# A two-layer transformer kernel on one core: the feed-forward as one stream of 71 steps a layer, its big weight loads issued from ScalarE's DMA queue

## The chip, the cores and the metric

One core of one Trainium2 chip runs the whole program in one launch. The metric is device time in microseconds (us). TensorE is PE, its weight load PEld, VectorE DVE, ScalarE ACT, GpSimd POOL, SyncE SP; "SPq" and "ACTq" in a row is a DMA issued by that engine.

## The reference, cut to what matters

The input is x (4 x 512 rows of 512, float32) and a context of 4 x 64 rows of 256. Two layers are applied, each an attention and a mixture of experts:

```
x = x + L0_cross_attention(layernorm(x), ctx, mask)      # 16 heads of 128
x = x + L0_ffn(layernorm(x), ...)
x = x + L1_cross_attention(layernorm(x), ctx)            # queries and keys rms-normalised
x = x + L1_ffn(layernorm(x), ...)

def ffn(x):                                               # x: 2048 x 512
    scores = softmax(x @ gate.T)                          # 8 experts
    topk_w, topk_idx = top_k(scores, 2)
    y = sum over the two experts e of w_e * (silu(x @ G_e) * (x @ U_e)) @ D_e     # F = 352
    return y + (silu(x @ Gs) * (x @ Us)) @ Ds             # shared expert, F = 704
```

## The kernel before, in words

Rows are worked in 16 tiles of 128. A layer is three stages, one after the other on all engines: `prep` (products of weights and context, written to DRAM), `attend` (16 tiles, one after the other) and `mixture` (the feed-forward). Every float32 product is three products of a split operand pair (high and low fp32r part), made by `matmul3`, lines 97, 98 and 99; so a weight needs a high part (a copy) and a low part (a subtraction) before PE may use it.

**attend.** PE's order for tile t, written by hand in `step`: scores of tile t+1 in two halves, between them the transposes of t's probabilities (line 655) and of the previous tile's normalised result (`result_transposes`, 675), then the gate products of that previous tile (`gate_products`, 684), the transposes of tile t+2 (619) and the outputs of t. DVE makes the normalised row t_xn (894), copies the logits out of PSUM (899), and SP stores the row to `xn` in DRAM (603). Layer 0 is written as straight-line code; layer 1 also makes queries and runs in a hardware loop.

**mixture.** It is four blocks with a barrier of all engines after each.
1. `route`: DVE makes the softmax, both choices, the rank of every row in its expert and its slot in a sorted array (lines 1145 to 1195, some 43 small operations), while SP loads one half of the shared expert (1689) and ACT (1714) and POOL split it.
2. `blocks` "s": the first shared half over 16 tiles, in a loop of two steps. POOL scatters each row tile twice to its slots in `sorted_rows` (1619, 32 scatters); SP loads row tiles and residuals, stores results, and every second step issues the three loads of one expert's weights:

```
def load_expert(sp, e):          # the L1699, L1701 and L1703 of the rows
    sp.dma_start(gu_e, gu_s)     # 128 x 2816
    sp.dma_start(dn_e[0:2 parts], dn_s)
    sp.dma_start(dn_e[last part], dn_s)
```
3. `blocks` "e": 39 expert blocks of 128 sorted rows. Each step splits the weights of the block to come: ACT the high parts (1460, 1467), POOL two of four low chunks (1637), DVE the others (1540, 1547).
4. `blocks` "f": the second shared half over 16 tiles; POOL gathers each row's two expert results (1625, 32 gathers), DVE weights and adds them (1554, 1557) and the result (1567).

In all three passes a PE step n is: gate and up products of n+1, first of four chunks; transposes of the hidden rows of n (1393); transposes of the rows of n+2 (1366); the other three chunks; the down product of n. The prefixes m0s, m0e and m0f in the rows are layer 0's passes.

Of the kernel before, what the change touches and what calls it, by code (L numbers as in the profile page):

```python
# [17 lines left out]
ALU = mybir.AluOpType  # L18
# [7 lines left out]
P = 128  # L26
# [401 lines left out]
def attend(nc, tag, x, s_x, a_raw, v_raw, s_wqraw, x_in, x_out, xn_out, logits, gate_t, a_d, v_d, mask, ident,  # L428
           s_ident, zero_rows=None):
# [5 lines left out]
    with ExitStack() as ctx:  # L435
# [26 lines left out]
        xT2 = sb("xT2", [P, KC, P])  # L462
        gate_sb = sb("gate", [P, KC, E])
# [62 lines left out]
        s_xt2 = sem("xt2")  # L526
        s_xT2 = sem("xT2")
        s_gatew = sem("gatew")
        s_gate = sem("gate")
        s_logits = sem("logits")  # L530
# [15 lines left out]
        def _(sp):  # L546
# [17 lines left out]
            sp.dma_start(gate_sb[:], gate_t.rearrange("(c p) e -> p c e", p=P)).then_inc(s_gatew, 16)  # L564
# [46 lines left out]
        def _(pe):  # L611
            def transposes(t):

                pe.wait_ge(s_xn, t + 1)
                pe.wait_ge(s_xlo, t + 1)
                if not isinstance(t, int) or t >= 3:
                    pe.wait_ge(s_xT2, t - 2)
# [41 lines left out]
            def outputs(t, j, b):  # L659
                pe.wait_ge(s_plo, t + 2)  # L660
                pe.wait_ge(s_y, t + 1)
                after(pe, s_logits, t)
# [8 lines left out]
            def result_transposes(t):  # L671
                pe.wait_ge(s_xn2, t + 1)

                for c in range(KC):
                    mm = pe.transpose(xt_ps[:, c, :], xn2[:, c * P:(c + 1) * P], ident[:])
                mm.then_inc(s_xt2, 1)

            def gate_products(t):

                pe.wait_ge(s_xT2, t + 1)  # L680
                if isinstance(t, int) and t == 0:
                    pe.wait_ge(s_gatew, 16)
                for c in range(KC):
                    mm = pe.matmul(o_ps[:, 0:E], xT2[:, c, :], gate_sb[:, c, :], start=(c == 0), stop=(c == KC - 1))
                mm.then_inc(s_gate, 1)

            def step(t, j, b, left):

                jn, bn = (j + 1) % TB, b + (j + 1) // TB
                first = isinstance(t, int) and t == 0  # L690
# [5 lines left out]
                if not first:  # L696
                    result_transposes(t - 1)
                if left >= 2:
                    scores(t + 1, jn, bn, 1)
                if not first:  # L700
                    gate_products(t - 1)
# [14 lines left out]
            result_transposes(NT - 1)  # L716
            pe.wait_ge(s_y, NT + 1)
            gate_products(NT - 1)

        @block.scalar  # L720
        def _(act):
# [48 lines left out]
            def result_copy(t):  # L770
                act.wait_ge(s_xt2, t + 1)
                after(act, s_gate, t)
                act.activation(xT2[:], xt_ps[:], ACT.Copy).then_inc(s_xT2, 1)

            def step(t, j, b, left):
# [9 lines left out]
                if not isinstance(t, int) or t > 0:  # L785
                    result_copy(t - 1)
# [29 lines left out]
            result_copy(NT - 1)  # L816

        @block.vector
        def _(dve):
# [67 lines left out]
            def result_norm(t):  # L887
# [4 lines left out]
                after(dve, s_xt2, t)  # L892
# [3 lines left out]

            def keep_logits(t):
                dve.wait_ge(s_gate, t + 1)
                dve.tensor_copy(logits[:, bass.ds(t, 1), :].rearrange("p t e -> p (t e)"), o_ps[:, 0:E]).then_inc(  # L899
                    s_logits, 1)  # L900

            def step(t, j, b, left):
# [8 lines left out]
                if not isinstance(t, int) or t > 0:  # L911
                    keep_logits(t - 1)
# [59 lines left out]
            keep_logits(NT - 1)  # L972
# [86 lines left out]
def route(nc, tag, logits, weight, slot, block_expert, load_weights, split_high, split_low, clear_lap):  # L1059


    with ExitStack() as ctx:
        sb, ps, sem = names(ctx, nc, tag)
        best = sb("best", [P, NT])
        probs = sb("probs", [P, NT, E])
        left = sb("left", [P, NT, E])
        equal = sb("equal", [P, NT, E])
        chosen = sb("chosen", [P, 2, NT, E])
        padded = sb("padded", [P, 2 * NT - 1, E], F32R)
        rank_code = sb("rank_code", [P, E])  # L1070
        earlier = sb("earlier", [P, P])
        ones = sb("ones", [P, P])

        earlier_r = sb("earlier_r", [P, P], F32R)
        ones_r = sb("ones_r", [P, P], F32R)
        zeros = sb("zeros", [P, NT - 1, E])
        taken_f = sb("taken_f", [P, E])
        taken = sb("taken", [P, E], F32R)
        s_taken = sem("taken")
        count = sb("count", [P, E])  # L1080
        count_i = sb("count_i", [P, E], I32)
        rest = sb("rest", [P, E])
        ends = [sb(f"ends{i}", [P, E]) for i in range(3)]
        row = sb("row", [P, NT, E])
        slot_f = sb("slot_f", [P, 2, NT])
        block_start = sb("block_start", [1, MAX_BLOCKS + 1])
        past = sb("past", [1, MAX_BLOCKS + 1, E])
        expert_f = sb("expert_f", [1, MAX_BLOCKS + 1])
        rank_ps = ps("rank_ps", [P, NT, E])
        count_ps = ps("count_ps", [P, E])  # L1090
        s_const = sem("const")
        s_step = sem("step")
        s_shift = sem("shift")
        s_exp = sem("exp")
        s_either = sem("either")
        s_rank = sem("rank")
        block = ctx.enter_context(nc.Block())

        @block.gpsimd
        def _(pool):  # L1100
# [16 lines left out]
        @block.sync  # L1117
        def _(sp):
            load_weights(sp)
# [84 lines left out]
def blocks(nc, tag, kind, w, src_tile, res_tile, out_tile, count, ident, s_ident, y, s_store, before=None,  # L1204
           early=None, beside=None, raw=None, loaded=None,
           block_expert=None, load_next=None, next_loaded=None, slot=None, scatter_to=None, gather_from=None,
           weight=None):

# [621 lines left out]
```

## Time and profile before

| | us |
|---|---|
| median of 3 runs (lowest, highest) | 2054.29 (2049.94, 2061.73) |
| profiled execution, its own time | 2044.95 |
| its span | 2043.3 |
| PE busy | 1813.2 (89%) |
| DVE busy | 1225.2 (60%) |
| ACT busy | 859.1 (42%) |
| POOL busy | 710.3 (35%) |

The span is first to last instruction of the profiled execution; about 1.7 us lie around it. Busy shares are means over stages with different limits, so each stage has to be read by itself. The stages follow each other without overlap: attend of layer 0 ends at 386.04 us of the span, its mixture at 933.34; the mixture of layer 1 runs from 1500.53 to the end.

### The profile page before, as it was taken

The numbers are of one execution on the slowest core, as the hardware profiler recorded it, in microseconds if no ns is written. First come the engines' busy times: TensorE is split into PE (matmuls) and PEld (weight loads), VectorE is DVE, ScalarE is ACT, GpSimd is POOL, SyncE is SP. The second block draws the span as 40 slices with busy tenths as digits, with TensorE's granted clock in tenths as the row PEclk, the third lists the DMA queues.
The fourth block names the chain that finished last, engine by engine and source line by source line (L and its number), as shares of the span: only waits on it lengthen the run. The fifth ranks groups of instructions, "written<-read, shape, count | busy, mean of one in ns | idle before, by whom it ended". The sixth has DMA issues, their size and how long they took to land. (4 is left out here: it accounts for less than half of the span.)

```text
span 2043.3 us, 32026 instructions
## 1 busy us (share of the span) xinstructions
PE 1813.2 (89%) x9426; PEld 1568.1 (77%) x9426; DVE 1225.2 (60%) x1820; ACT 859.1 (42%) x1382; POOL 710.3 (35%) x488
## 2 busy tenths in 40 slices
PE   7769899498799998995968999999949979999898
PEld 5457777388799997994646888888748869999797
DVE  2267776533488888553646454545443368888655
ACT  1233332121499998220224232323212269999621
POOL 0033332332255554220006343535342235555322
PEclk9979999699899999997999999999969989999999
DMA  8964442288422421567782303030038932232264
GB/s 288 274 212 159 151 140 78 84 291 298 163 81 82 135 82 62 162 199 282 204 229 83 114 31 113 31 113 31 26 105 312 328 112 76 92 131 77 72 196 164
DMA packets 175683, 299.30 MB, mean 146 GB/s; under 512 B 15234, under 2 KB 67074, under 8 KB 173314
## 3 DMA queue, kind: packets, MB, share of 16 engines
q1 hardware_dynamic: 131458, 248.13, 36.1%
q0 software_dynamic: 10368, 33.56, 5.1%
q10 hardware_dynamic: 33792, 16.78, 2.8%
q8 instruction: 35, 0.57, 0.1%
q14 instruction: 30, 0.25, 0.0%
HBM read 183.86 MB, written 114.56 MB: 146 GB/s over the span
## 5 line engine op out<-in xcount | busy, mean ns | idle before, releaser
L1637 POOL TENSOR_TENSOR m_gu_lo<-m0w_gu,m_gu_hi 128x704 fp32r<-128x704 f32 x80 | 145.6, 1821 | 145.5 <-ACT m_gu_hi L1460 145.5
L1637 POOL TENSOR_TENSOR m_gu_lo<-m1w_gu,m_gu_hi 128x704 fp32r<-128x704 f32 x80 | 145.8, 1824 | 143.6 <-ACT m_gu_hi L1460 143.6
L1460 ACT ACTIVATE m_gu_hi<-m0w_gu 128x704 fp32r (+1 forms) x160 | 125.9, 789 | 22.1 <-PE m0e_gu_ps L99 19.1
L1460 ACT ACTIVATE m_gu_hi<-m1w_gu 128x704 fp32r (+1 forms) x160 | 126.0, 789 | 21.5 <-PE m1e_gu_ps L99 17.0
L1540 DVE TENSOR_TENSOR m_gu_lo<-m0w_gu,m_gu_hi 128x704 fp32r<-128x704 f32 x80 | 104.7, 1310 | 31.8 <-ACT m_gu_hi L1460 30.0
L1540 DVE TENSOR_TENSOR m_gu_lo<-m1w_gu,m_gu_hi 128x704 fp32r<-128x704 f32 x80 | 105.0, 1314 | 29.9 <-ACT m_gu_hi L1460 28.3
L1619 POOL DMA_INDIRECT sorted_rows<-m_src,m_slot x64 | 61.8, 965 | 158.9 <-DMA m_src<-xn 135.8
L97 PE MATMUL t_s_ps<-t_a_hi,t_x_hi 128*128 128x512 f32 x256 | 107.0, 418 | 8.6 <-DVE t_a_lo L854 4.5
L97 PE MATMUL t_q_ps<-t_wq_hi,t_x_hi 128*128 128x512 f32 x256 | 102.8, 402 | 6.2 <-ACT t_qsq L734 4.6
L97 PE MATMUL t_o_ps<-t_v_hi,t_p_hi 128*128 128x512 f32 x256 | 105.3, 411 | 1.7 <-DVE logits L899 1.4
L97 PE MATMUL m0e_gu_ps<-m_gu_hi,m0e_xT 128*128 128x352 f32 x312 | 104.6, 335 | 1.6 <-POOL m_gu_lo L1637 1.6
L97 PE MATMUL m1e_gu_ps<-m_gu_hi,m1e_xT 128*128 128x352 f32 x312 | 104.6, 335 | 1.4 <-POOL m_gu_lo L1637 1.4
L99 PE MATMUL t_s_ps<-t_a_hi,t_x_lo 128*128 128x512 f32 x256 | 103.4, 404 | 0.0
L98 PE MATMUL t_s_ps<-t_a_lo,t_x_hi 128*128 128x512 f32 x256 | 103.1, 403 | 0.0
L98 PE MATMUL t_o_ps<-t_v_lo,t_p_hi 128*128 128x512 f32 x256 | 102.7, 401 | 0.0
L99 PE MATMUL t_o_ps<-t_v_hi,t_p_lo 128*128 128x512 f32 x256 | 102.5, 400 | 0.0
L98 PE MATMUL t_q_ps<-t_wq_lo,t_x_hi 128*128 128x512 f32 x256 | 102.4, 400 | 0.0
L99 PE MATMUL t_q_ps<-t_wq_hi,t_x_lo 128*128 128x512 f32 x256 | 102.2, 399 | 0.0
L98 PE MATMUL m0e_gu_ps<-m_gu_lo,m0e_xT 128*128 128x352 f32 x312 | 101.2, 324 | 0.0
L99 PE MATMUL m0e_gu_ps<-m_gu_hi,m0e_xT_lo 128*128 128x352 f32 x312 | 101.2, 324 | 0.0
L98 PE MATMUL m1e_gu_ps<-m_gu_lo,m1e_xT 128*128 128x352 f32 x312 | 101.2, 324 | 0.0
L99 PE MATMUL m1e_gu_ps<-m_gu_hi,m1e_xT_lo 128*128 128x352 f32 x312 | 101.1, 324 | 0.0
(352 smaller groups left out, 5278.4 us busy)
## 6 DMA issues: line engine op xcount, KB each, us to landing
expert_rows<-m_y SPq DMA_DIRECT2D x78, 256.0 KB, 2.0
v<-p_v_st SPq DMA_DIRECT2D x64, 256.0 KB, 4.2
a<-p_a_st ACTq DMA_DIRECT2D x64, 256.0 KB, 5.4
a_raw<-a SPq DMA_DIRECT2D x32, 512.0 KB, 6.3
v_raw<-v SPq DMA_DIRECT2D x32, 512.0 KB, 7.6
m_src<-xn SPq DMA_DIRECT2D x64, 256.0 KB, 4.7
m_res<-x SPq DMA_DIRECT2D x64, 256.0 KB, 3.8
m0w_gu<-in_gu SPq DMA_DIRECT2D x9, 1408.0 KB, 7.6
```

The costliest lines, as they stand in the source:

```text
L97: pe.matmul(out, hi_w, hi_x, start=start, stop=False)
L98: pe.matmul(out, hi_w, lo_x, start=False, stop=False)
L99: return pe.matmul(out, lo_w, hi_x, start=False, stop=stop)
L1460: act.activation(gu_hi[:, c], gu_raw(e, c), ACT.Copy).then_inc(s_guhi, 1)
L1540: dve.tensor_tensor(gu_lo[:, c], gu_raw(e, c), gu_hi[:, c].bitcast(F32), ALU.subtract).then_inc(s_gulo[1], 1)
L1619: pool.indirect_dma_start(out=scatter_to, out_offset=bass.IndirectOffsetOnAxis(ap=slot[:, k, m:m + 1], axis=0), in_=src[:, m % 2], in_offs ...
L1637: pool.tensor_tensor(gu_lo[:, c], gu_raw(e, c), gu_hi[:, c].bitcast(F32), ALU.subtract).then_inc(s_gulo[0], 1)
```

## The change

**In attend** `result_transposes`, `result_copy`, `gate_products` and the copy of the logits go, with the waits on them. The gate's 8 columns are now 4 more columns in each of the shared expert's gate and up tiles (352 becomes 356 in the first 16 steps of the stream), and ACT copies the logits from there.

**route, blocks and mixture** are replaced by one function `feed_forward`: one block a layer, all straight-line code, 71 steps of the same form as before:

| steps | work |
|---|---|
| 0 to 15 | first shared half of tiles 0 to 15, with the gate columns |
| 16 to 25 | second shared half of tiles 0 to 9 (AHEAD = 10) |
| 26 to 64 | the 39 expert blocks |
| 65 to 70 | second shared half of tiles 10 to 15; POOL's 32 gathers; tiles 0 to 9 get their expert rows from DVE (`late_result`) |

The routing chain on DVE is cut into pieces that stand in steps 15 to 18, behind that step's own DVE work; the Exp is ACT's, in step 15; three products for the ranks are PE's, in step 17. POOL scatters all 16 tiles after the slots are known, from 4 staging buffers that SP reloads, then waits for all scatters and loads the sorted rows of steps 26 and 27 itself. The gathers wait for the store of the last expert block. Weights are split in the stream: `fresh(n)` is 0 at step 0, 1 at step 16, and 2 to 41 at steps 26 to 65.

The loads of the weights move from SP to ACT:

```diff
-            def load_expert(sp, e):
-                sp.dma_start(gu_e..., gu_s...).then_inc(s_experts, 16)
...
+        def weights(eng, n):
+            if n == 0:
+                eng.dma_start(w_gu[:, SECOND_SLOT], gu[E + 1]).then_inc(s_second, 16)
+                load_down(eng, SECOND_SLOT, s_second, E + 1)
+            if 2 <= n < 14 and n % 2 == 0:
+                load_expert(eng, n // 2 - 1)
+            if n == 14:
...
+                load_expert(eng, FIRST_SLOT)
+            if n == RANK_STEP + 2:
+                eng.wait_ge(s_dlo, 2 * FC)
+                eng.wait_ge(s_blocks, 1)
+                load_expert(eng, SECOND_SLOT)
...
         def _(act):
+            for n in range(STEPS):
+                v_gu, v_d = fresh(n + 2), fresh(n + 1)
+                weights(act, n)
...
+                hidden_copy(n)
...
         def _(pool):
+            pool.wait_ge(s_slot, 1)
+            for m in range(NT):
+                pool.wait_ge(s_staged[m % STAGED], 16 * (m // STAGED + 1))
+                for k in range(2):
+                    pool.indirect_dma_start(out=sorted_d, ..., in_=staged[:, m % STAGED], ...)
+            for i in range(STAGED):
+                pool.wait_ge(s_scatter[i], 32 * (NT // STAGED))
+            for n in range(STEP_E, STEP_E + 2):
+                pool.dma_start(src[:, n % 2], row_tile(sorted_d, n - STEP_E))
...
         def _(dve):
+                if n == NT - 1:
+                    route_scores()
+                if n == NT:
+                    route_sums()
+                if n == RANK_STEP:
+                    route_slots()
+                if n == RANK_STEP + 1:
+                    route_blocks()
```

The first shared half's weights stay on SP, in four chunks by which the splitting can begin. Where the order moves, at three places:

PE in attend of layer 0, one tile (t_pt_ps are the transposed probabilities, t_xt_ps the transposed rows, t_o_ps the output accumulator); before:

```order
L655 MATMUL t_pt_ps<-all_ident,t_p 128x128 x8
L675 MATMUL t_xt_ps<-all_ident,t_xn 128x128 x4
L97 MATMUL t_s_ps<-t_a_hi,t_x_hi 128x512
```

In the changed kernel the eight transposes (now line 645) stand directly ahead of the scores, and the four gate products of line 684 are gone too.

SP in the loop of pass "s" before, one of its two steps:

```order
L1321 DMA m_src<-xn 128x512
L1699 DMA m0w_gu<-in_gu 128x2816
L1701 DMA m0w_d<-in_dn 128x2x512
L1703 DMA m0w_d<-in_dn 96x512
L1329 DMA x<-m_y 128x512
L1331 DMA m_res<-x 128x512
```

and ACT in the changed kernel, at the beginning of its stream (m_d_hi is a weight's high part, m_hT the transposed hidden rows, m_xT the transposed rows):

```order
L1474 ACTIVATE m_d_hi<-m_w_d 128x512 x3
L1259 DMA m_w_gu<-in_gu 128x2816
L1249 DMA m_w_d<-in_dn 128x2x512
L1250 DMA m_w_d<-in_dn 96x512
L1489 ACTIVATE m_hT<-m_ht_ps 128x384
L1454 ACTIVATE m_xT<-m_xt_ps 128x512
L1478 ACTIVATE m_logits<-m_gu_ps 128x8
L1484 ACTIVATE m_act_gate<-m_gu_ps 128x352
```

The three loads of an expert stood on SP between the loads of row tiles and the store of a result; now they stand on ACT ahead of a step's first copy.

POOL in the changed kernel, from the second half's split to the experts' (m_slot are the slots, m_staged the staging buffers):

```order
L1730 TENSOR_TENSOR m_gu_lo<-m_w_gu,m_gu_hi 128x2x352 x2
L1753 DMA sorted_rows<-m_staged,m_slot 4992x512 x32
L1760 DMA m_src<-sorted_rows 128x512 x2
L1229 TENSOR_LOAD m_block_expert
```

The 32 scatters stood one pair a step beside pass "s", each pair behind its row tile's load; now they stand in one row behind the slots, and the first two loads of sorted rows stand behind them.

## Rows read from the trace of the kernel before

**Rows 1.** Engine windows: stretch, us, busy of PE, PEld, DVE, ACT, POOL, PEclk, DMA share, GB/s.
```profile
386.04:411.75 25.71, 5.52 (x25) 5.12 (x26) 16.88 (x43) 5.11 (x7) 16.82 (x16) 0.50 0.37 135
411.75:534.30 122.55, 113.30 (x634) 105.53 (x633) 37.86 (x62) 25.16 (x48) 28.71 (x30) 0.95 0.86 299
386.04:933.34 547.30, 493.89 (x2857) 459.48 (x2857) 355.49 (x519) 302.23 (x539) 221.45 (x157) 0.95 0.46 154
1500.53:2043.30 542.77, 489.94 (x2857) 455.54 (x2857) 355.93 (x519) 302.21 (x539) 221.68 (x157) 0.96 0.46 155
```

**Rows 2.** Timeline, one tile of attend, layer 0: start, us, engine, operation, [idle before <-releaser].
```profile
243.52 1.04 PE L655 MATMUL t_pt_ps<-all_ident,t_p 128*128 128x128 f32 x8
245.80 0.66 PE L675 MATMUL t_xt_ps<-all_ident,t_xn 128*128 128x128 f32 x4 [1.25 <-DVE t_xn L894]
...
249.33 0.95 PE L684 MATMUL t_o_ps<-t_gate,t_xT 128*128 128x8 f32 x8
259.36 1.04 PE L655 MATMUL t_pt_ps<-all_ident,t_p 128*128 128x128 f32 x8
...
250.31 0.17 DVE L899 COPY logits<-t_o_ps 128x8 f32<-128x8 f32 x1 [2.30 <-PE t_o_ps L684]
```

**Rows 3.** PE's waits, attend of layer 0, 130 to 360 us: total us, times, longest.
```profile
PE t_xt_ps L675 <- DVE t_xn L894: 16.3, 12, 2.7
```

**Rows 4.** Timeline, from attend's last row store to the first products of pass "s".
```profile
381.00 0.33 SPq L603 DMA_DIRECT2D xn<-t_xn  x1
...
392.08 0.29 DVE L1167 TENSOR_TENSOR m0r_padded<-m0r_chosen 128x128 fp32r<-128x128 f32 x1
...
392.39 2.83 ACT L1714 ACTIVATE m_gu_hi<-m0w_gu 128x704 fp32r<-128x704 f32 x4 [4.84 <-DMA m0w_gu<-in_gu]
...
412.82 1.28 ACT L1454 ACT_TABLE_LOAD   x1
...
424.13 0.39 PE L99 MATMUL m0s_y_ps<-m_d_hi,m0s_hT_lo 128*128 128x512 f32 x1
```

**Rows 5.** Timeline, ACT and DVE in pass "s" of layer 0: one undisturbed step, one disturbed.
```profile
439.19 0.49 ACT L1473 ACTIVATE m0s_hT<-m0s_ht_ps 128x384 fp32r<-128x384 f32 x1 [2.90 <-PE m0s_ht_ps L1393]
443.01 0.52 DVE L1535 TENSOR_TENSOR m0s_hidden<-m0s_act_gate,m0s_gu_ps 128x352 f32<-128x352 f32 x1 [2.06 <-ACT m0s_act_gate L1454]
445.85 0.49 ACT L1473 ACTIVATE m0s_hT<-m0s_ht_ps 128x384 fp32r<-128x384 f32 x1 [2.88 <-PE m0s_ht_ps L1393]
456.76 0.49 ACT L1473 ACTIVATE m0s_hT<-m0s_ht_ps 128x384 fp32r<-128x384 f32 x1 [2.89 <-PE m0s_ht_ps L1393]
```

**Rows 6.** PE's waits in the stretch of layer 0's mixture: total us, times, longest.
```profile
PE m0s_xt_ps L1366 <- DMA m_src<-xn: 7.7, 3, 2.8
```

**Rows 7.** The scatters' landings (view of line 1619); the page's row of the sorted rows' loads.
```profile
DMA to landing us min/median/max: 2.7/7.0/9.5
...
m0e_src<-sorted_rows SPq DMA_DIRECT2D x39, 256.0 KB, 2.7
```

**Rows 8.** Timeline, last expert result to the first gathers; the gathers' landings (line 1625).
```profile
813.33 0.58 ACT L1478 ACTIVATE m_y<-m0e_y_ps 128x512 f32<-128x512 f32 x1
816.23 1.00 POOL L1625 DMA_INDIRECT m0f_rows<-expert_rows,m_slot  x1 [9.68 <-DMA expert_rows<-m_y]
817.53 0.96 POOL L1625 DMA_INDIRECT m0f_rows<-expert_rows,m_slot  x1 [0.31 <-issue]
...
DMA to landing us min/median/max: 3.7/4.5/6.2
```

**Rows 9.** Timeline, layer 0's last result and the first DMA of layer 1.
```profile
929.04 0.69 DVE L1567 TENSOR_TENSOR m_y<-m0f_part,m0f_y_ps 128x512 f32<-128x512 f32 x1 [1.04 <-PE m0f_y_ps L99]
...
933.34 0.40 SPq L170 DMA_DIRECT2D p_ctx<-in_ctx_t  x1
```

**Rows 10.** Timeline: an expert's weight load on SP, and ACT's own stores in prep.
```profile
447.71 0.35 SPq L1699 DMA_DIRECT2D m0w_gu<-in_gu  x1
...
28.56 4.46 ACTq L301 DMA_DIRECT2D a<-p_a_st  x4
```

More of the change, by code:

```diff
@@ L1077, in route @@
[L1077 to L1088, printed above, removed]
@@ L1198, in stored @@
-def stored(eng, s_store, count):
-    for par in range(2):
-        eng.wait_ge(s_store[par], 16 * ((count + 1 - par) // 2 + 1))
[L1204 to L1207, printed above, removed]
-    streamed = kind == "experts"
-    with ExitStack() as ctx:
-        sb, ps, sem = names(ctx, nc, tag)
-        if early is None:
-            src = sb("src", [P, 2, D])
-            s_src = [sem(f"src{i}") for i in range(2)]
-        else:
-            src, res, s_src, s_res = early
-        xT = sb("xT", [P, 2, KC, P], F32R)
-        act_gate = sb("act_gate", [P, 2, F])
-        hidden = sb("hidden", [P, 2, F])
-        hT = sb("hT", [P, FC, P], F32R)
-        xT_lo = sb("xT_lo", [P, 2, KC, P], F32R)
-        hT_lo = sb("hT_lo", [P, FC, P], F32R)
-        gu_hi, gu_lo, d_hi, d_lo = w
-        if gather_from is not None:
-            rows = sb("rows", [P, 2, 2, D])
-            part = sb("part", [P, 2, D])
+        either_r = sb("either_r", [P, NT, E], F32R)
@@ new lines, in feed_forward @@
+        best = temporary(NT)
+        probs = temporary(NT, E)
+        left = temporary(NT, E)
+        equal = temporary(NT, E)
+        chosen = temporary(2, NT, E)
+        HALO = NT // 2
+        sums = [temporary(HALO + NT, E) for _ in range(2)]
+        ranks = temporary(NT, E)
+        row = temporary(NT, E)
+        count = temporary(E)
+        rest = temporary(E)
+        ends = [temporary(E) for _ in range(3)]
+        slot_f = temporary(2, NT)
+        past = temporary(MAX_BLOCKS, E)
@@ L1243, in blocks @@
+        s_scatter = [sem(f"scatter{i}") for i in range(STAGED)]
+        s_rawgu = [sem(f"rawgu{c}") for c in range(KC)]
+        s_rawd = sem("rawd")
+        s_gatew = sem("gatew")
+        s_second = sem("second")
+        s_experts = sem("experts")
+        s_last = sem("last")
+        s_lap = sem("lap")
+        s_const = sem("const")
+        s_gatehi = sem("gatehi")
+        s_gatelo = sem("gatelo")
         s_xt = sem("xt")
@@ L1257, in blocks @@
         s_hTl = sem("hTl")
-        s_down = sem("down")
+        s_y = sem("y")
+        s_ye = sem("ye")
+        s_step = sem("step")
+        s_shift = sem("shift")
+        s_exp = sem("exp")
+        s_either = sem("either")
+        s_rank = sem("rank")
+        s_ranked = sem("ranked")
+        s_slot = sem("slot")
+        s_blocks = sem("blocks")
+        s_rows = [sem(f"rows{i}") for i in range(ROWS)]
         s_part = sem("part")
-        s_y = sem("y")
+        s_comb = sem("comb")
@@ L1262, in blocks @@
+        s_lateres = [sem(f"lateres{i}") for i in range(FAR)]
+        s_lateout = sem("lateout")
+        s_latestore = [sem(f"latestore{i}") for i in range(FAR)]
         block = ctx.enter_context(nc.Block())
-        loops = (count - 3) // 2
-        middle = NT // 2 if streamed else None
-        def stream(eng, step, between=None):
-            for start, end in ((0, loops),) if middle is None else ((0, middle), (middle, loops)):
-                with eng.Fori(start, end) as i:
-                    for u in range(2):
-                        step(2 * i + u, u, i, 4)
-                if between is not None and start == 0:
-                    between()
-            for n in range(2 * loops, count):
-                step(n, n % 2, n // 2, count - n)
+        full = (FC - 1) * P
@@ L1770, in program @@
             with ExitStack() as ctx:
-                logits = ctx.enter_context(nc.sbuf_tensor(f"logits{layer}", [P, NT, E], F32))
                 with ExitStack() as attention:
```

1049 lines of the change are left out of this document (532 added, 517 removed).

## The prediction

> **What bounds the kernel now.** I read the windows by stage first, then the timeline of one tile or step in each stage, then the waits. In the feed-forward PE is busy 493.89 of 547.30 us in layer 0 and 489.94 of 542.77 in layer 1 [rows 1]: PE sets it, and only some 53 us a layer can go. They lie in places. Before the first product stand 25.7 us with PE busy 5.5, the routing, with DVE busy 16.88 in 43 operations [rows 1]. In pass "s" a step is 445.85 - 439.19 = 6.66 us, but some take 456.76 - 445.85 = 10.91 [rows 5]; PE waited 7.7 us in three of them for a row tile, 2.6 each [rows 6], and the other 10.91 - 6.66 - 2.6 = 1.7 us are products at a lower granted clock (the window shows 0.95 on average). There the DMA engines are 0.86 busy [rows 1]. In attend of layer 0 a tile takes 259.36 - 243.52 = 15.84 us, and PE waits in it for the normalised row (1.25 us here, 16.3 in 12 tiles) while DVE waits 2.30 us for the gate products [rows 2, 3]: the two wait for each other, in a ring through the gate.
>
> **Attend without the gate.** Of layer 0's 15 distances between tiles, ten are such, two are longer and three at the end have no such wait. Out of PE's 15.84 go the wait of 1.25 and the two operations, 0.66 and 0.95 as recorded, of which I count 1.2 since recorded products overlap: 13.4. Out of DVE's cycle go 2.30 + 0.17 [rows 2], which is 13.4 as well. Both meet, so I take a gain of 2.35 a tile: 12 x 2.35 = 28.2. Two tiles give only PE's 1.3 (2.6), the last tile's own tail 1.25 + 1.2 = 2.5. The stage's end is 386.04 - 381.00 = 5.0 us after its last store's issue [rows 1, 4], since logits follow the store; where nothing follows, an end like that is 933.34 - 929.73 = 3.6 after the last result [rows 9]: 1.5. Sum **-34.8**. In layer 1 PE is the bound, so only its own operations go: 16 x 1.3 + 1.5 = **-22.3**.
>
> **The feed-forward, laid out anew from its start T.** The steps are the same work on PE (24 products of 352 columns, 9 of 512, 7 transposes), so I keep 6.66.
> - Start. The first weights were at ACT 392.39 - 386.04 = 6.35 us after T; a high part is 2.83 / 4 = 0.71 [rows 4] and low parts follow behind; they now come in four chunks. I take the first product at T + 10, bounds 8 and 13. Before, it stood 25.7 after T and step 1 began 424.13 + 0.25 - 411.75 = 12.6 after it [rows 4]. The table load of 1.28 us before the first silu lay beside PE's products there and I add it, since ACT now has the weights to split first: step 1 begins at T + 24.0.
> - 64 steps to step 65: 64 x 6.66 = 426.2. The gate columns: 16 x 24 x 4 columns, at 5.9 us for a step's 13,056 columns 0.45 ns each, 0.7.
> - Routing. DVE is free in a step from 443.53 to 446.34 [rows 5], 2.8, less 0.69 for the result [rows 9]: 2.1. The products of PE between the hidden transposes and the down product give about 2 us more before a late low part of the hidden rows stops PE. At 0.3 us an operation [rows 4], step 15 adds 12 of them, three low parts of 0.69 and the wait for Exp with its table (1.6): 7.3, so 7.3 - 2.1 - 2.1 = 3.1 late. Step 16 adds 13 operations (3.9 - 2.1 = 1.8 late), step 17 19 small ones (3.9, 1.8 late), step 18 1.3 (none). 6.7 us, and 2 x 1.7 for the clock as in pass "s": 10.1. Bounds: 0, if PE's slack is larger, and 20, if POOL's splitting beside it slows the small operations (DVE's 43 were 16.88 us [rows 1], not 43 x 0.3).
> - The sort. The product of step 17 ends 5.6 into it, the slots 4.0 later: 2.9 after step 18 begins. 32 scatters at 0.96 + 0.31 = 1.27 (the gathers' rate, [rows 8]) are 40.6; the last lands between 2.7 and 7.0 later [rows 7], and I take 4.0, near the gathers' 4.5 [rows 8], since no weights are in flight then; POOL's load of sorted rows 2.7 [rows 7]. Together 50.2. PE wants those rows in step 24, 6 x 6.66 + 1.2 = 41.2 after step 18. So 9.0 and one clock dip, 10.7. The queue of POOL holds the expert splits behind those scatters, but these are due later than the rows.
> - The end. From step 65 PE needs 6 steps, 40 us. The gathers: the last expert's result 0.3, its store and the first gather 816.23 - 813.33 = 2.9, 31 x 1.27 = 39.4, landing 4.5 [rows 8], DVE some 2.2 (two sums, one result), and 3.6 to the next stage [rows 9]: 52.9. So the gathers end last, by about 9 us, and PE's steps lie beside them.
> - Sum: 24.0 + 426.2 + 0.7 + 10.1 + 10.7 + 52.9 = 524.6 against 547.3 in layer 0, **-22.7**; in layer 1 0.9 more for its longer end, 525.5 against 542.8, **-17.3**.
>
> **The weight loads on ACT.** Three issues an expert. On SP one took 0.35 us; ACT's own stores in prep took 4.46 for four, 1.1 each [rows 10]. 3 x 0.35 to 3 x 1.1 is 1.0 to 3.4 us ahead of the copy of the hidden rows. ACT waits 2.9 us for exactly that copy's transposes in a shared step [rows 5], so at 0.35 it is hidden and at 1.1 it costs up to 0.5 in seven steps, 3.5 a layer. I take 0, nearer to the same kind of transfer on SP. Steps 44 to 46, beside experts, have less slack, and some 1 us may go. SP loses the three issues before the store of a result; 1.0 us there never stopped PE by itself, since the rows are loaded three steps ahead. What made the rows late is then the bytes in flight. The rows moved 299 GB/s at a DMA share of 0.86 [rows 1]. In the new steps 0 to 15 the scatters are gone, 2 of the 6 row-sized transfers a step beside the weights, so I take no such waits. The Trainium skill says (DMA: Bandwidth & Descriptors, section on issuing engines not being separate DMA queues) that DMAs issued by scalar, sync or gpsimd run on the same 16 DMA engines and interleave, and that issuing from several saves only the sequencer's time. By that rule the move of the queue alone wins nothing and the late rows of pass "s" would stay, 24 us more (rival A); the trace's share of 0.86 agrees that engines, not issues, were full. By the bytes of the row, 1957 stands.
>
> **The sum.** -34.8 - 22.3 - 22.7 - 17.3 = -97.1 against the profiled execution's own 2044.95: 1947.9. That execution is 9.3 under the median 2054.29; the prediction goes by the median: **1957 us**.
>
> **Rivals.**
> - A, the rows stay late. Weights from a second queue fill the same DMA engines (0.86 busy before, [rows 1]) ahead of row tiles; the three late steps of layer 0 (3 x 4.25, with smaller ones 17 us in all) and some 7 in layer 1 come back. The four staging buffers need a scatter to land (7.0) and a reload (2.7), 9.7 against 10.2 us that the others' scatters take, so a late SP adds up to 9 a layer. For: that share. Against: fewer bytes a step. 1957 + 24 is 1981, with the staging 1999.
> - B, the stalls of routing and sort hide. Scatters land at once, PE's slack is larger than I read: 10.1 + 9 a layer back, 1957 - 38 = 1919.
> - C, the other side. The new blocks are straight-line code, 142 steps instead of loops, with twice PE's instructions. If fetching that code costs PE time, it decides from 97 / 142 = 0.7 us a step on; at 1 us the time is 2099. For: nothing here shows such a large block. Against: layer 0's attend is straight-line now, and PE's only large wait there is for DVE [rows 3].
> - D, the change does less than it says: the attend gain shrinks since another ring (scores, probabilities) closes at 14.5 us a tile: 13 less, 1970, inside the range.
>
> **How the numbers follow.** Forecast, with D, 0.45; A 0.27; B 0.20; C 0.05; the rest 0.03. The range takes in B and A with most of the staging term: 1908 (B with a start at T + 8 and faster gathers, 11 less) to 2005 (A with 6 for ACT's issues). A measurement can tell about 0.5%, 10 us. All cases but C lie 40 us or more below 2054: faster 0.93, the same 0.02, slower 0.05.
>
> **What would show it.** Attend of layer 0: no wait of PE on t_xn, tiles 13.4 apart; layer 1: 1.3 less each. The first product some 10 us after T. DVE's routing in steps 15 to 18 with PE waiting for hT_lo in steps 16 to 18. POOL's 32 scatters at 1.27, then a PE wait of about 9 us on a load of sorted rows at step 24. A last stretch in which POOL gathers and PE is done 9 us before the end. Wrong would be: waits on row tiles in steps 1 to 14 (A), step distances above 6.7 with waits that no operation releases (C), or no PE wait at step 24 (B).

## The result, and the profile after

The changed kernel takes 1993.88 us (median of 4 runs, 1990.45 to 1995.58) against 2052.11 for the kernel before: a ratio of 0.9706, 95% interval 0.967 to 0.9742. The forecast was 1957, with a range of 1908 to 2005. So the time lies inside the range, but 37 us above the forecast case, and where rival A ended (1981 to 1999).

Engine windows of the changed kernel's profiled execution (span 1990.8 us), the stretches of layer 0's stream one after the other and then both whole feed-forwards; columns as in [rows 1]:

```profile
347.57:357.57 10.00, 2.21 (x9) 1.47 (x9) 2.67 (x4) 3.89 (x7) 2.33 (x3) 0.50 0.91 290
372.00:468.40 96.40, 89.72 (x524) 82.91 (x523) 32.22 (x53) 20.72 (x52) 0.00 (x0) 1.00 0.74 257
468.40:513.60 45.20, 40.93 (x243) 37.63 (x242) 28.68 (x76) 16.30 (x29) 11.29 (x10) 1.00 0.52 177
513.60:575.50 61.90, 47.07 (x248) 43.78 (x247) 19.48 (x29) 16.16 (x29) 31.03 (x30) 0.86 0.76 271
575.50:834.20 258.70, 258.70 (x1555) 243.43 (x1554) 233.24 (x312) 242.22 (x424) 132.52 (x76) 1.00 0.28 92
834.20:897.08 62.88, 42.67 (x209) 37.26 (x207) 37.03 (x56) 8.68 (x17) 33.22 (x32) 0.84 0.79 270
347.57:897.08 549.51, 494.11 (x2843) 458.61 (x2843) 360.24 (x535) 312.97 (x567) 216.99 (x159) 0.95 0.51 175
1438.89:1990.80 551.91, 493.82 (x2843) 459.39 (x2843) 359.13 (x535) 313.39 (x567) 215.22 (x159) 0.95 0.52 174
```

First compare the last two rows with those of before [rows 1]. The feed-forward of layer 0 takes 549.5 us and took 547.3; that of layer 1 551.9 and took 542.8. In these two executions the rewritten stage lost 2.2 and 9.1, together 11.4 us. The whole gain stands ahead of it: attention of layer 0 ends at 347.57 instead of 386.04 (38.5 less), and from one feed-forward to the next, prep and attention of layer 1, it is 1438.89 - 897.08 = 541.8 instead of 1500.53 - 933.34 = 567.2 (25.4 less). 63.9 - 11.4 = 52.5 is the difference of the spans. By the medians the whole gain is 58.2, so the loss in the feed-forward is known to a few us only (b1 below gives the old one 548.7 and 549.8).

Attention of layer 0 in the timeline of DVE, two results one tile apart, and PE's waits there (130 to 345 us):

```profile
143.31 0.69 DVE L842 TENSOR_TENSOR t_y<-x_tiles,t_o_ps 128x512 f32<-128x512 f32 x1 [0.17 <-PE t_o_ps L99]
145.80 2.60 DVE L850 TENSOR_SCALAR t_xn<-t_y,t_mv,t_rstd 128x512 f32<-128x512 f32 x1 [0.67 <-POOL t_rstd L948]
156.63 0.69 DVE L842 TENSOR_TENSOR t_y<-x_tiles,t_o_ps 128x512 f32<-128x512 f32 x1 [0.18 <-PE t_o_ps L99]
```
```profile
PE t_o_ps L97 <- DVE t_p_lo L837: 2.4, 1, 2.4
PE t_pt_ps L645 <- POOL t_p L943: 1.6, 1, 1.6
```

The engine windows of twelve tiles:

```profile
143.31:303.15 159.84, 159.18 (x745) 127.71 (x744) 146.66 (x216) 53.07 (x58) 65.94 (x49) 1.00 0.50 171
```

A tile takes 13.32 us, forecast 13.4. The wait of [rows 3] is gone, and PE is busy 159.2 of 159.8 us: PE alone sets the tile now. DVE, busy 146.7, waits 0.2 us a tile for PE's output, so the two nearly meet, as the sum had it.

Then the five inner stretches. In steps 1 to 14 (the second row) PE is busy 89.7 of 96.4 us. In steps 20 to 26 (the fourth) it is 47.1 of 61.9. The experts' 39 steps (the fifth) have no idle time. In the tail (the sixth) PE is idle 20 of 62.9. Those three places hold most of the idle time, and the experiments are about them.

**Steps 1 to 14.** Timeline of the changed kernel, an expert's loads on ACT's queue, SP's row tiles, and the transposes on PE that want them:

```profile
376.73 0.35 ACTq L1253 DMA_DIRECT2D m_w_gu<-in_gu  x1
380.40 0.46 SPq L1291 DMA_DIRECT2D m_src<-xn  x1
387.14 0.48 SPq L1291 DMA_DIRECT2D m_src<-xn  x1
388.99 0.66 PE L1376 MATMUL m_xt_ps<-all_ident,m_src 128*128 128x128 f32 x4 [2.22 <-DMA m_src<-xn]
```

The weights go out at 376.73, 3.7 us before the row tile of 380.40. That tile was needed at 386.8 and PE waited 2.2 us for it: it took over 8 us to land. From step 3 on this happens in every second step, always the one behind a weight load: the six row tiles issued next after a load took 6.6 to 8.5 us to land, the tiles between them 2.9 to 3.7.

**Steps 20 to 26.** POOL's scatters, the last expert's load on ACT, SP's row tiles (line 1291) and reloads of the staging buffers (line 1302), and PE's transposes. A line with x2 is two issues with what SP waited between them:

```profile
502.57 1.12 POOL L1753 DMA_INDIRECT sorted_rows<-m_staged,m_slot  x1 [28.08 <-DVE m_slot L1636]
511.61 0.96 POOL L1753 DMA_INDIRECT sorted_rows<-m_staged,m_slot  x1 [0.30 <-issue]
523.16 0.96 POOL L1753 DMA_INDIRECT sorted_rows<-m_staged,m_slot  x1 [10.59 <-DMA m_staged<-xn]
```
```profile
506.52 0.33 ACTq L1253 DMA_DIRECT2D m_w_gu<-in_gu  x1
508.12 1.38 SPq L1291 DMA_DIRECT2D m_src<-xn  x1
509.55 7.18 SPq L1302 DMA_DIRECT2D m_staged<-xn  x2
519.14 3.08 SPq L1302 DMA_DIRECT2D m_staged<-xn  x2
522.26 0.43 SPq L1291 DMA_DIRECT2D m_src<-xn  x1
537.53 0.45 SPq L1291 DMA_DIRECT2D m_src<-xn  x1
550.28 0.44 SPq L1291 DMA_DIRECT2D m_src<-xn  x1
```
```profile
522.30 1.11 PE L1376 MATMUL m_xt_ps<-all_ident,m_src 128*128 128x128 f32 x4 [7.48 <-DMA m_src<-xn]
543.17 1.11 PE L1376 MATMUL m_xt_ps<-all_ident,m_src 128*128 128x128 f32 x4 [4.58 <-DMA m_src<-xn]
554.42 0.66 PE L1376 MATMUL m_xt_ps<-all_ident,m_src 128*128 128x128 f32 x4 [1.78 <-DMA m_src<-xn]
562.29 0.66 PE L1376 MATMUL m_xt_ps<-all_ident,m_src 128*128 128x128 f32 x4 [0.99 <-DMA m_src<-sorted_rows]
```

Three things go wrong at once. First, the last expert's load leaves ACT at 506.52, 4 us after the first scatter. The row tile that SP issues behind it at 508.12 lands 14.1 us later, and PE waits 7.5 us for it; this tile stands ahead of the reloads, so they did not hold it. Second, POOL issues the scatters of the first four tiles, two a tile and 1.27 us apart, and then waits 10.6 us for the first reload, which was issued at 509.55 and took 13.3 us to land. Third, SP works in order and stands at the reloads until a buffer's scatters have landed (7.18 us for the first two). The row tiles behind them leave late, at 537.53 and 550.28, some 1 and 2 us before PE wants them, and PE waits 4.6 and 1.8 us. For the sorted rows 1.0 is left. These waits are 14.8 us; PE's own work takes 47.1 us instead of 40, at a granted clock of 0.86 on average.

**The tail.** The last expert result's copy on ACT and its store, first and last gather, last result on DVE, next stage:

```profile
834.78 0.58 ACT L1498 ACTIVATE m_y<-m_y_ps 128x512 f32<-128x512 f32 x1
835.39 0.32 SPq L1338 DMA_DIRECT2D expert_rows<-m_y  x1
```
```profile
841.36 1.01 POOL L1770 DMA_INDIRECT m_w_gu<-expert_rows,m_slot  x1 [13.95 <-DMA expert_rows<-m_y]
883.08 0.95 POOL L1770 DMA_INDIRECT m_w_gu<-expert_rows,m_slot  x1 [0.30 <-issue]
```
```profile
892.95 0.69 DVE L1670 TENSOR_TENSOR m_y<-m_w_d,m_y_ps 128x512 f32<-128x512 f32 x1
897.08 0.39 SPq L170 DMA_DIRECT2D p_ctx<-in_ctx_t  x1
```

From the copy to the first gather it is 6.6 us and was taken as 2.9 (the store alone is 6.0 ahead of the gather); the gathers run at 1.35 instead of 1.27; from the last gather to the last result it is 9.9 instead of 6.7.

### The profile page after: what moved, and what is told of

The parts are those of the page before. It is cut to its first block and busy times, and to the rows that moved or that the text cites. A ratio compares the mean times of both kernels' runs of the same rounds, so it can differ in the third digit from the quotient of the medians.

```text
span 1990.8 us, 27774 instructions
## 1 busy us (share of the span) xinstructions
PE 1763.4 (89%) x9014; PEld 1525.0 (77%) x9014; DVE 1227.0 (62%) x1819; ACT 863.8 (43%) x1405; POOL 699.8 (35%) x491
## 5 line engine op out<-in xcount | busy, mean ns | idle before, releaser
L1730 POOL TENSOR_TENSOR m_gu_lo<-m_w_gu,m_gu_hi 128x704 fp32r<-128x704 f32 x168 | 292.5, 1742 | 486.9 <-ACT m_gu_hi L1466 486.7
L97 PE MATMUL m_gu_ps<-m_gu_hi,m_xT 128*128 128x352 f32 (+1 forms) x1136 | 385.7, 340 | 6.7 <-POOL m_gu_lo L1730 6.7
L98 PE MATMUL m_gu_ps<-m_gu_lo,m_xT 128*128 128x352 f32 (+1 forms) x1136 | 373.9, 329 | 0.0
L99 PE MATMUL m_gu_ps<-m_gu_hi,m_xT_lo 128*128 128x352 f32 (+1 forms) x1136 | 373.4, 329 | 0.0
L1466 ACT ACTIVATE m_gu_hi<-m_w_gu 128x704 fp32r (+1 forms) x336 | 265.5, 792 | 34.5 <-PE m_gu_ps L99 21.7
L1552 DVE TENSOR_TENSOR m_gu_lo<-m_w_gu,m_gu_hi 128x704 fp32r<-128x704 f32 x168 | 227.7, 1356 | 35.7 <-ACT m_gu_hi L1466 35.4
L97 PEld LDWEIGHTS m_gu_ps<-m_gu_hi,m_xT 128*128 128x128 f32 x1136 | 220.2, 194 | 13.4 <-issue 7.4
L98 PEld LDWEIGHTS m_gu_ps<-m_gu_lo,m_xT 128*128 128x128 f32 x1136 | 219.9, 194 | 5.4
L99 PEld LDWEIGHTS m_gu_ps<-m_gu_hi,m_xT_lo 128*128 128x128 f32 x1136 | 219.2, 193 | 0.0
L97 PE MATMUL m_y_ps<-m_d_hi,m_hT 128*128 128x512 f32 x426 | 171.0, 402 | 22.0 <-DVE m_hT_lo L1570 21.9
```

Source lines behind the costliest of these rows:

```text
L97: pe.matmul(out, hi_w, hi_x, start=start, stop=False)
L98: pe.matmul(out, hi_w, lo_x, start=False, stop=False)
L99: return pe.matmul(out, lo_w, hi_x, start=False, stop=stop)
L1466: act.activation(gu_hi[:, c, :, 0:F], raw_gu(expert(v), c), ACT.Copy).then_inc(s_guhi, 1)
L1552: dve.tensor_tensor(gu_lo[:, c, :, 0:F], raw_gu(e, c), gu_hi[:, c, :, 0:F].bitcast(F32), ALU.subtract).then_inc(s_gulo[1], 1)
L1730: pool.tensor_tensor(gu_lo[:, c, :, 0:F], raw_gu(e, c), gu_hi[:, c, :, 0:F].bitcast(F32), ALU.subtract).then_inc(s_gulo[0], 1)
```

## The experiments

Twelve more kernels ran, each with runs of the kernel before beside it. Times are medians; the ratio is to the kernel before, with its 95% interval. All but the last-named start from the changed kernel (0.9706, 0.967 to 0.9742). Timelines and stages are those of one profiled execution each.

**e1_weights_on_sp**: the queue move undone.

```diff
+                weights(sp, n)          # in SP's step, behind load_rows(n + 3)
-                weights(act, n)
```

> The eleven weight loads a layer go back to SyncE's queue, behind the load of a row tile and ahead of the store of a result; all else is the changed kernel (1993.9 us). Theory 1 (the bytes in flight and the short lead of the row tiles make them late, whichever engine issues): within 10 us of 1994, row waits in every second step of 2 to 14 stay. Theory 2 (the second queue is what pushes the row tiles back): the row waits of steps 2 to 14 go, 8 us a layer, so 1978 or less. If SyncE's own issues, some 1.2 us an expert ahead of the stores, matter: 2000 or more.

1977.81 us, 0.9627 (0.9605 to 0.965): faster by 16 us. Timeline, SP and PE in the step that answers to the one above:

```profile
383.92 0.47 SPq L1291 DMA_DIRECT2D m_src<-xn  x1
384.43 0.43 SPq L1253 DMA_DIRECT2D m_w_gu<-in_gu  x1
390.17 0.60 PE L1377 MATMUL m_xt_ps<-all_ident,m_src 128*128 128x128 f32 x4
```

The row tile now goes out first and PE does not wait. In steps 1 to 14 of layer 0 PE waited 0.6 us in all, against 6.7. Theory 1, as written, fell: putting the loads on ACT costs 16 us. Theory 2, 1978 or less, came out. But this run changes two things, the queue and the moment, since ACT issues ahead of a step's first copy, some 4 us before SP gets to the row tile.

**e5_act_behind_rows**: ACT's queue, the later moment.

```diff
-                weights(act, n)                 # ahead of hidden_copy(n)
                 if n + 2 < STEPS:
                     rows_copy(n + 2)
+                weights(act, n)
```

> The weight loads stay on ScalarE's queue but stand behind a step's two copies instead of ahead of the first, so they are issued some 4 us later, after SyncE's issue of the row tile. Theory A (it is the moment: the weights go out 4 us ahead of the row tile and their bytes stand before it): the row waits of steps 2 to 14 go as with the loads on SyncE's queue, 1975 to 1983. Theory B (it is the second queue, which shares the DMA engines with SyncE's whenever both hold work): the waits stay, 1989 to 1998.

1985.62 us, 0.9679 (0.9651 to 0.9706): between the two, and neither theory alone. The timeline, ACT, SP and PE:

```profile
383.06 0.47 SPq L1291 DMA_DIRECT2D m_src<-xn  x1
383.18 0.35 ACTq L1253 DMA_DIRECT2D m_w_gu<-in_gu  x1
390.04 0.66 PE L1376 MATMUL m_xt_ps<-all_ident,m_src 128*128 128x128 f32 x4 [0.57 <-DMA m_src<-xn]
```

Here the row tile leaves 0.1 us ahead of the weights (0.5 in e1), and PE still waits 0.57 us for it. The landings show the difference. The six row tiles of layer 0 that leave just ahead of a weight load took 3.1 to 3.7 us on the weights' own queue (e1) and 5.9 to 7.7 on another (here). Counted by the distances of ACT's copies of the hidden rows, steps 1 to 14 of both layers together take 193.2 us in the changed kernel, 188.6 here and 179.0 in e1: of 14.2 us the moment is 4.6 and the queue 9.6. Steps 20 to 26 are alike in the changed kernel and e1 (125.5 and 125.4 in both layers), so the gain of e1 lies in steps 1 to 14.

**e2_rows_early**: each row tile a step earlier.

```diff
-                if n + 3 < STEPS and n + 3 not in (STEP_E, STEP_E + 1):
-                    load_rows(n + 3)
+                if n + 4 < STEPS and n + 4 not in (STEP_E, STEP_E + 1):
+                    load_rows(n + 4)
...
             load_rows(2)
+            load_rows(3)
```

> Each row tile is loaded one step earlier, as soon as its buffer is free, so 13 us instead of 6.5 ahead of its transposes. Theory 1 (rows are late since SyncE issues them too late for a landing of 6 to 10 us, and behind its waits for the staging buffers): the waits of steps 2 to 14 go, 8 us a layer, and those of steps 21 and 23 become one wait for the sort at step 24, which the scatters set; 0 to 10 us a layer there. Together 1958 to 1978. Rival (the DMA engines are full and an earlier issue lands no earlier): 1988 or more.

1971.88 us, 0.9599 (0.9579 to 0.962), as expected. Steps 1 to 14 take 88.4 us in layer 0 instead of 96.5, with no wait, and from step 65 to the next stage it is 59.4 instead of 62.9. Steps 20 to 26 take 65.5 instead of 62.0: PE comes earlier to the sort and waits there for the same scatters, now 10.5 us for the sorted rows at step 24.

**e3_no_reload** and **e9_early_late_no_reload**: the reloads left out, and POOL's waits for them, from the changed kernel and from e8 below. Tiles 4 to 15 then scatter the rows of tiles 0 to 3.

```diff
-                    for m in range(STAGED * (k + 1), STAGED * (k + 1) + 2):
-                        load_staged(m)
...
-                    for m in range(STAGED * (k + 1) + 2, STAGED * (k + 2)):
-                        load_staged(m)
```

> The 12 reloads of the staging buffers are left out, so tiles 4 to 15 scatter the rows of tiles 0 to 3 (that part of the computation is changed). Theory (SyncE waits at those reloads for scatters to land, and the row tiles of steps 21 to 23 stand behind it): the PE waits for row tiles at steps 21 and 23 go, POOL's 32 scatters take 41 us instead of 53, and what is left is one wait for the sort of 5 to 12 us at step 24: about 10 a layer, 1970 to 1980. Rival (the bytes of the scatters and of the load of the last expert make rows late): the waits stay, 1988 or more.

> Row tiles one step early and late residuals behind the store (1970.4), and the 12 reloads of the staging buffers left out (tiles 4 to 15 scatter the rows of tiles 0 to 3: that part of the computation is changed). Theory (with early rows the sort's chain, from the slots to the first sorted rows, sets the wait before the experts, and the reloads make it 57 us where the 32 scatters alone need 41 and their landing): 10 to 14 us a layer less, 1942 to 1951. Rival (landing and load of the sorted rows set the chain): 0 to 4 a layer, 1962 to 1970.

1965.29 us, 0.9583 (0.9552 to 0.9613), and 1943.47, 0.9468 (0.9453 to 0.9484). e3 came out below both its ranges, e9 in its theory's. In e3 steps 20 to 26 take 49 us instead of 62, but the step from 20 to 21 still takes 14.8. Its row tile, issued behind the last expert's load of step 19, landed after 13.4 us with no reload on SP's queue:

```profile
510.65 1.31 SPq L1291 DMA_DIRECT2D m_src<-xn  x1
524.07 1.11 PE L1374 MATMUL m_xt_ps<-all_ident,m_src 128*128 128x128 f32 x4 [6.33 <-DMA m_src<-xn]
```

So part of the rival holds: that wait is of the bytes in flight, weights and scatters, which these runs do not tell apart. The two later waits of PE for row tiles, 4.6 and 1.8 us, are gone here; they were of the reloads. In e9 POOL's chain is

```profile
495.59 1.12 POOL L1752 DMA_INDIRECT sorted_rows<-m_staged,m_slot  x1 [27.38 <-DVE m_slot L1635]
538.49 1.15 POOL L1759 DMA_DIRECT2D m_src<-sorted_rows  x2 [2.45 <-DMA sorted_rows<-m_staged,m_slot]
```

42.9 us from the first scatter to the sorted rows' load, near the 32 x 1.27 + 4.0 = 44.6 of the prediction; with reloads it is 559.29 - 502.57 = 56.7. From e8 to e9 steps 20 to 26 shrink by 13.5 and 13.6 us in the two layers, so the reloads cost 13 to 14 us a layer.

**e4_late_after_store** and **e8_act_early_late**: the late tiles' residual loads behind the last expert result's store, alone and with e2's edit.

```diff
-                if n == STEP_L - 1:             # ahead of the store
-                    for f in range(FAR):
-                        load_late(f)
                 sp.dma_start(row_tile(out, m), y[:, n % 2]).then_inc(s_store[n % 2], 16)
+                if n == STEP_L - 1:
+                    for f in range(FAR):
+                        load_late(f)
```

> The eight residual loads of the late tiles move from ahead of the last expert result's store to behind it. Theory (the store lands 6 us after its issue since those loads stand before it, and the first gather waits for it): first gather 3 us earlier, the chain of gathers sets the end, 1986 to 1990. Rival (the end is set by VectorE's sums, or the gathers are slowed by the same loads instead): 1992 to 1996.

> Weights on ScalarE's queue as in the changed kernel, row tiles one step earlier and the late residuals behind the store. Alone the first gave 1971.9 and the second 2000.1, since row tiles in the tail came later then. Theory (with rows early the tail is bound by the gathers, so their earlier start counts): 1964 to 1969. Rival (the loads behind the store slow the gathers or the rows again): 1971 to 1978.

2000.06 us, 0.9738 (0.9717 to 0.9759), and 1970.4, 0.959 (0.9572 to 0.9608). In e4 the first gather did come 2.9 us behind the store and the last one at 880.28, but the last result 2.5 later than in the changed kernel:

```profile
838.55 1.01 POOL L1770 DMA_INDIRECT m_w_gu<-expert_rows,m_slot  x1 [10.85 <-DMA expert_rows<-m_y]
```
```profile
848.92 1.12 PE L1376 MATMUL m_xt_ps<-all_ident,m_src 128*128 128x128 f32 x4 [6.49 <-DMA m_src<-xn]
869.97 1.12 PE L1376 MATMUL m_xt_ps<-all_ident,m_src 128*128 128x128 f32 x4 [5.34 <-DMA m_src<-xn]
```
```profile
895.41 0.69 DVE L1670 TENSOR_TENSOR m_y<-m_w_d,m_y_ps 128x512 f32<-128x512 f32 x1
```

PE waits 6.5 and 5.3 us for row tiles, DVE's ten late sums queue up behind that, and they end last, not the gathers. The theory fell for the kernel as it is. Of the rival the mechanism held, VectorE's sums at the end, and its time did not; against the changed kernel the intervals overlap. With the rows early (e8) the last gather is followed by the last result in 7.1 us, so there the gathers set the end. Its 1970.4 lies between its two ranges, and against e2 the edit is within the interval.

**e6_sp_early_late**: e8 with the weights on SP's queue.

> Three edits together: weights on SyncE's queue, row tiles one step earlier (alone 1971.9), residual loads of the late tiles behind the last expert result's store. With the rows early no row waits are left in steps 2 to 14, so the queue of the weights should be worth nothing more; the tail is then bound by the gathers, which begin 3 us earlier a layer: 1962 to 1968. If the weights on SyncE's queue delay the reloads of the staging buffers: 1970 or more.

1972.56 us, 0.9619 (0.9595 to 0.9642), against 0.959 (0.9572 to 0.9608) on ACT's. The forecast of 1962 to 1968 missed. The other case, 1970 or more, was tied to late reloads, and POOL's chain from the first scatter to the sorted rows' load is 57.6 us after 56.6 in e8, too little to show that. Once the row tiles have 13 us of lead, the queue of the weights is worth nothing that can be measured, either way.

**e7_act_early_late_n22** and **e10_early_late_pieces**: e8 with the last expert's load three steps later, or in pieces.

```diff
-            if n == RANK_STEP + 2:              # e7
+            if n == RANK_STEP + 5:
```
```diff
-                load_expert(eng, SECOND_SLOT)   # e10
+            c = n - RANK_STEP - 2
+            if 0 <= c < KC:
+                eng.dma_start(w_gu[:, SECOND_SLOT, c], gu[SECOND_SLOT][:, c]).then_inc(s_experts, 16)
+            if c == KC - 1:
+                load_down(eng, SECOND_SLOT, s_experts, SECOND_SLOT)
```

> Weights on ScalarE's queue, row tiles one step earlier, late residuals behind the store, and the load of the last expert (2.1 MB, issued in step 19, where the scatters and reloads begin) three steps later. Theory (that load stands before the first reloads and scatters, and the sort's chain is 10 us longer by it): the sort's wait shrinks by 6 to 10 us a layer against the same kernel without this edit, 1945 to 1956. Rival (the reloads' wait for scatters sets the chain alone): 0 to 3 a layer, 1960 to 1968.

> As the kernel with early rows and late residuals (1970.4), but the last expert's load of step 19 goes out in pieces over steps 19 to 22 (four of 352 KB, the down part with the last). Theory (that load of 2.1 MB stands before the first staging reload, which POOL waited for 10 us): the first wait falls to 3 us or less and no other grows as much, 4 to 7 us a layer, 1956 to 1963. Rival (the bytes delay the reloads whenever they go out, as with the whole load three steps later): 1967 to 1973.

1970.79 us, 0.9602 (0.9586 to 0.9618), and 1965.33, 0.9573 (0.9557 to 0.9589), the latter between its two ranges. In e7 POOL's first wait for a reload falls from 10.1 to 3.4 us, so the load does delay that reload, but a wait of 6.6 appears where the load now goes out and the chain stays (56.9 us after 56.6 in e8). Its time lies above both ranges, on the rival's side. In e10 the first wait is 6.1 and the chain 55.2; the intervals overlap with those of e8, so a gain of 5 us is not settled.

**e11_six_buffers**: e10 with two staging buffers more, and two reloads a step.

```diff
+        def place(m):
+            return (m, 0) if m < STAGED + 2 else ((m - STAGED - 2) % STAGED, 1 + (m - STAGED - 2) // STAGED)
+        def stage(m):
+            b = place(m)[0]
+            return staged[:, b] if b < STAGED else w_d[:, SECOND_SLOT, b - STAGED]
...
+                if 0 <= k < 5:
+                    for m in range(STAGED + 2 + 2 * k, STAGED + 4 + 2 * k):
+                        load_staged(m)
```

> As the kernel with the last expert's load in pieces (1965.3), but with six staging buffers: two row tiles more are staged where the second shared half's down weights stood, so the first reload has a lead of two tiles, and SyncE issues two reloads a step. Theory (POOL's chain of scatters is 55 us, against 43 without reloads, since a buffer's scatter has to land and its reload to come in the time of three other tiles): the chain falls to 45 to 50, 5 to 10 us a layer, 1945 to 1955. Rival (the reloads are slow by the DMA engines' load, so a lead only moves the wait to a later reload): 1960 to 1967.

1959.58 us, 0.9539 (0.9518 to 0.956): by the medians the fastest of the kernels that leave nothing out. POOL's chain is 546.74 - 495.35 = 51.4 us, in the scatters' rows

```profile
495.35 1.12 POOL L1774 DMA_INDIRECT sorted_rows<-m_staged,m_slot  x1 [27.37 <-DVE m_slot L1656]
512.03 0.96 POOL L1774 DMA_INDIRECT sorted_rows<-m_staged,m_slot  x1 [1.64 <-DMA m_staged<-xn]
528.84 0.96 POOL L1774 DMA_INDIRECT sorted_rows<-m_staged,m_slot  x1 [4.51 <-DMA m_staged<-xn]
546.74 1.16 POOL L1780 DMA_DIRECT2D m_src<-sorted_rows  x2 [2.53 <-DMA sorted_rows<-m_staged,m_slot]
```

so 3.8 us less than e10's 55.2, where 5 to 10 were expected: the first wait is 1.6, but a later one is 4.5. The time lies between the ranges of theory and rival, and each holds in part.

**b1_before_no_gate**: the old routing, passes and queues with the new attention.

```diff
-attend(..., x_att, xn_d, logits, w("gate_t"), ...)
+attend(..., x_att, xn_d, ...)           # the changed kernel's attend
+sp.dma_start(logits, x[0:P, 0:NT * E])  # stands for the logits
```

> The kernel before with the changed kernel's attend, so without the gate: the logits are not computed but loaded, 128 rows of the input standing in for them (that part of the computation is left out); routing, passes and weights on SyncE as before. Theory (all that the change gained is attend's; the new feed-forward is no faster than the old one): 2052 - 38.5 - 25.4 = 1988, so 1984 to 1994. Rival (the new feed-forward gains too, and what attend shows is partly given back in it): 2005 or more.

1983.66 us, 0.9661 (0.9642 to 0.9679). Its feed-forward of layer 0 runs from 350.04 to 898.76 us, 548.7, that of layer 1 from 1438.23 to the end at 1988.0, 549.8; the changed kernel's took 549.5 and 551.9. The gain of the changed kernel is reached, by the medians passed by 10 us, without its feed-forward. The intervals touch at their ends (0.967 and 0.9679), so that the old one is faster is not settled. Two things are not the same in this run: it makes no logits at all, which cost the changed kernel 0.1 us in each of 16 steps a layer, and rows go to other slots. With that in mind it shows that the new feed-forward gains no more than a few us, if anything.

## Why the prediction came out as it did, step by step

The sum was -97.1 us against its execution; the spans differ by 52.5. The direction was right, the forecast case was not.

- **Attention** was forecast at -34.8 and -22.3 and came to -38.5 and -25.4. That the ring through the gate was what held a tile was read rightly; both terms are a little too small, by 6.8 us together. Of these, 2.0 are twelve tiles of layer 0 that gained 15.84 - 13.32 = 2.52 instead of 2.35; where the rest lies stays open.
- **The start**: first product at T + 10, measured 357.57 - 347.57 = 10.0; step 1 at T + 24.0, measured 24.4. The steps themselves, 6.65 and with the gate columns 6.77, are as forecast.
- **Row tiles in steps 1 to 14**, taken as 0, cost 8.5 us in layer 0 (96.5 for 13 steps of 6.77). The step that failed is the sentence that what made rows late before were the bytes in flight, and that fewer bytes end it. Bytes did fall (257 GB/s, share 0.74, after 299 and 0.86), and rows were late all the same, because ACT sends the weights out ahead of the row tile that is due next. I had looked at ACT's issue times (hidden, as forecast: 0.35 to 0.73 us each) and not at which transfer then goes first. e1 and e5 show both halves: the moment, and the second queue. e2 shows the remedy with the queue left where it is, a longer lead.
- **Routing** was forecast at 10.1 and cost 45.1 - 6 x 6.66 = 5.1, of which 1.2 is PE's wait for row tiles. PE waited 3.1 us for DVE, all between the copies of the hidden rows of steps 16 and 17, so its slack was larger than read, as rival B had it, and no clock dip followed (granted clock 1.00 in these steps).
- **The sort** was forecast at 10.7 and cost 62.0 - 40.0 = 22.0, and not where it was put: I had PE wait once, at step 24, for sorted rows, with POOL at 1.27 all along. POOL waits for reloads (e9: 13 to 14 us), SP, held up in those reloads, is late with row tiles, and the last expert's load makes one row tile land after 14.1 us. Three readings failed. "No weights are in flight then" is true of the last scatter (4.0 us from issue to the load behind it), not of the first: the change itself issues 2.1 MB at step 19, and the scatters behind it landed after some 10 us. The staging sum set 9.7 us against 8 x 1.27 = 10.2, but from a buffer's second scatter only 7 x 1.27 = 8.9 are left, so even by the rows of before four buffers were 0.8 us short in each round. And one clock dip of 1.7 was counted where products at the lower granted clock (0.86 on average) cost some 7. The staging term stood in rival A as up to 9 a layer, and it belonged to the sum.
- **The tail** was forecast at 52.9 and is 62.9. The first gather comes 3.7 us later behind the last result's copy, since the store stands behind residual loads that SP had just issued (in e4, without them, the gather follows the store in 2.9 instead of 6.0). The gathers' rate costs 2.4, and most of the rest is late row tiles with DVE's sums behind them (57.6 in all in e8, where rows and store are put right).

In layer 0, against the forecast: start 0.4, row tiles 8.5, gate columns 0.7 (0.11 and not 0.04 a step), routing -5.0, sort 11.3, experts -1.0 (258.7 for 39 steps of 6.66), tail 10.0: 24.9, and the stage missed by 549.5 - 524.6 = 24.9. Rival A named the mechanism (rows late behind weights from a second queue, and the staging) and its time. It had 0.27 where the forecast had 0.45. That its time fits as well is in part luck: routing came out 5 us a layer below the forecast and the tail 10 above it, and A had neither. Rival B is excluded by the 22 us at the sort, C by the experts' stretch, straight-line code in which PE is busy 258.7 of 258.7 us, and D by the tiles of 13.32 us.

The rule weighed in the prediction, that transfers from several issuers run on the same DMA engines and interleave (the Trainium skill, DMA: Bandwidth & Descriptors, section on issuing engines not being separate DMA queues), would have given 1981 as a whole; 1994 was measured. That moving the issue alone wins nothing agrees with the runs: e6 and e8 differ by nothing between the issuers. With the shorter lead the issuer did matter: 9.6 us in steps 1 to 14 lie between e5 and e1, where the order on one queue had protected the small transfer, and there the measurement decides. The Trainium skill (DMA: Bandwidth & Descriptors, section Queues, rings and completion order) says that a DMA engine takes turns between the queues it has work for, packet by packet. e5 fits that: a row tile issued 0.1 us ahead of the weights on another queue took 6.9 us to land, and 3.3 when it stood in front of them on the same one (e1). The turns themselves no run here shows.

## What to carry to other kernels

Before a transfer moves to another queue, write down which transfer is due next in each step and which one is then issued first; here one queue kept the small transfer first (3.3 us to land), and two gave that up (6.9). A stage that is one stream moves its barriers into its queues: for each wait on an in-order engine, list what stands behind it (here a reload's wait for a scatter held the row tiles). Where a load waits for its buffer alone, issue it when the buffer is free and not a step later: that was worth 22 us here (e2), and the queue 16 (e1), with intervals that overlap. And a kernel change with several parts needs the run that keeps one part and undoes the rest: b1 shows that the attention alone carries this gain.

## What was not expected of the hardware

A row tile of 256 KB took 2.7 us to land in the median of the sorted rows (the page's), 8.5 behind an expert's 2.1 MB from another queue, and 14.1 where 2.1 MB and scatters were in flight together.

VectorE's normalisation t_xn (128 x 512) takes 2.60 us in twelve tiles of layer 0's attention and 0.55 in the last four. POOL and DVE, a tile of each kind (the first t_xn is shown above, at 145.80):

```profile
145.73 2.38 POOL L954 TENSOR_TENSOR t_a_lo<-a_raw,t_a_hi 128x1024 fp32r<-128x1024 f32 x1
318.78 0.55 DVE L850 TENSOR_SCALAR t_xn<-t_y,t_mv,t_rstd 128x512 f32<-128x512 f32 x1 [0.66 <-POOL t_rstd L948]
```

In all twelve a split on POOL (t_a_lo or t_v_lo, 2.38 us) begins 0.07 us ahead of it, and t_xn ends some 0.3 us after that split; in the last four POOL has no split. So the two go together tile by tile, in the kernel before as well. No run varied it, so that POOL's split is the cause is not shown. It can cost little here, as PE is busy 159.2 of the 159.8 us of those tiles.
